# Layer 1's attention: 279 of the 512-column products of keys, values and queries given as two of 256 columns

## The diff under test

`wide_product` gives one 512-column product as two of 256 columns each, with the same stationary operand, as long as a counter is over zero. The counter is set from the table `HALVED` at the end of each step for the products after it. The table's 64 entries sum to 279. Which bank is written, the order of the groups and all waits are as before.

```diff
-            ins = pe.matmul(self.values_bank(i) if kv else self.bank[0], hs[:, part, at:at + P], self.Wkv[ws][:, h, w], start=(k == 0), stop=(k == 2))
+            ins = self.wide_product(self.values_bank(i) if kv else self.bank[0], hs[:, part, at:at + P], self.Wkv[ws][:, h, w], k)
         ins.then_inc(S["c_V" if kv else "c_K"], 1)
+
+    def wide_product(self, out, stationary, moving, k):
+
+        widths = 2 if self.halved > 0 else 1
+        self.halved -= 1
+        w = moving.shape[-1] // widths
+        for x in range(widths):
+            ins = self.pe.matmul(out[:, x * w:(x + 1) * w], stationary, moving[:, x * w:(x + 1) * w],
+                                 start=(k == 0 and x == 0), stop=(k == 2), skip_group_check=True)
+        return ins
...
-            ins = pe.matmul(self.bank[2], self.Wq[ws][:, j // PH, (j % PH) * P:(j % PH + 1) * P], hs[:, part, :], start=(k == 0),
-                            stop=(k == 2))
+            ins = self.wide_product(self.bank[2], self.Wq[ws][:, j // PH, (j % PH) * P:(j % PH + 1) * P], hs[:, part, :], k)
         ins.then_inc(S["c_Q"], 1)
...
+    HALVED = (0, 0, 3, 9, 9, 9, 9, 5, 9, 0, 9, 0, 9, 9, 9, 5,
+              9, 5, 1, 5, 1, 5, 1, 1, 1, 5, 1, 3, 7, 9, 9, 9,
+              1, 3, 9, 0, 0, 0, 0, 0, 9, 0, 9, 0, 9, 9, 9, 5,
+              9, 1, 1, 9, 1, 5, 1, 1, 1, 9, 1, 7, 1, 3, 0, 0)
+
     def l1_tensor(self):
...
+        self.halved = 0
...
             self.intra_tensor(i)
+            self.halved = self.HALVED[i + 1] if known(i + 1) else 0
             if i < 8:
                 self.queries_block(1, i)
```

## What the kernel has to compute

```python
x = x + gate0 * L0_attention(modulated_norm(x))
x = x + gate0b * L0_experts(modulated_norm(x))
h = layernorm(x) * (1 + ca) + sa
Q, K, V = h @ Wq + bq, h @ Wk + bk, h @ Wv + bv      # 128 -> 16 heads x 64
Q, K = relu(Q), relu(K)
# with c = cos(pi t / 2T), s = sin(pi t / 2T) of the token's place t
S_cos += (K*c) outer V ; S_sin += (K*s) outer V      # running sums over tokens
num = (Q*c) @ S_cos + (Q*s) @ S_sin ; den = the same with V = 1
x = x + gate1 * ((num / max(den, 1e-6)) @ Wo + bo)
x = x + gate1b * L1_experts(modulated_norm(x))
```

## The kernel as it stood

| | |
|---|---|
| median of 3 runs | 846.57 us (842.71 to 848.76) |
| profiled execution | 841.48 us |
| its span | 840.2 us |
| granted TensorE clock, mean | 0.982 |
| TensorE busy | 790.9 us (94%), 13678 products |
| weight loads busy | 690.1 us (82%), 13678 loads |
| VectorE, ScalarE, GpSimd busy | 604.1, 434.4 and 395.2 us |
| share of TensorE in the chain that ended last | 76% |

### One profiled run, no edit

How to read it: one execution, slowest core, us unless ns; L and a number is a source line. 1 busy time by engine, 2 the same in 40 slices (tenths; PEclk the granted TensorE clock), 3 DMA queues, 4 the chain that set the end, 5 groups by cost and what they waited for, 6 DMA issues and landing times.

```text
span 840.2 us, 32365 instructions
## 1 busy us (share of the span) xinstructions
PE 790.9 (94%) x13678; PEld 690.1 (82%) x13678; DVE 604.1 (72%) x1779; ACT 434.4 (52%) x942; POOL 395.2 (47%) x399
## 2 busy tenths in 40 slices
PE   6999985599997899999999999999999999989998
PEld 5767765599996688888888888888898888879887
DVE  7898886467555776675777786786867777768865
ACT  6556623445444756566566465574665554523321
POOL 5358886426464735643646646447433533400000
PEclk9999996799999999999999999999999999999999
DMA  9814140224413000000100100200000000048751
GB/s 294 270 45 183 37 144 14 76 76 133 129 50 110 27 4 4 28 4 4 53 4 4 28 4 3 55 4 3 4 3 4 4 3 4 3 88 159 146 116 39
DMA packets 67903, 49.65 MB, mean 59 GB/s; under 512 B 5343, under 2 KB 62774, under 8 KB 67376
## 3 DMA queue, kind: packets, MB, share of 16 engines
q1 hardware_dynamic: 64288, 42.41, 18.7%
q0 software_dynamic: 3328, 5.16, 1.9%
q10 hardware_dynamic: 144, 0.02, 0.0%
HBM read 33.20 MB, written 16.10 MB: 59 GB/s over the span
## 4 chain that ended last, share of the span: by engine, by line
PE 76%; POOL 7%; DVE 7%; issue 5%; ACT 3%; DMA 2%; SPq 0%; DVEq 0%; POOLq 0%; ACTq 0%
PE psum L1599 11%; PE psum L1704 7%; PE psum L1755 7%; PE psum L1729 7%; PE psum L2388 6%; PE psum L1283 6%; POOL disp L312 5%; PE psum L1634 5%; PE psum L1666 5%; PE psum L2406 4%; PE psum L1744 4%; PE psum L1646 3%; PE psum L1617 3%; PE psum L1318 3%; POOL sb_l_y L231 2%
## 5 line engine op out<-in xcount | busy, mean ns | idle before, releaser
L2287 POOL TENSOR_TENSOR sb_a_qr<-sb_h,sb_a_csq 128x512 f32<-128x512 f32 x64 | 81.0, 1287 | 91.9 <-PE psum L1729 88.1
L1599 PE MATMUL psum<-sb_wkv,sb_a_hs 128*128 128x512 f32 x384 | 122.2, 426 | 1.7 <-ACT sb_a_hs L2075 0.7
L2287 POOL TENSOR_TENSOR sb_a_qr<-sb_a_qp,sb_a_csq 128x512 f32<-128x512 f32 (+1 forms) x64 | 72.2, 1150 | 95.7 <-PE psum L1729 95.7
L1883 ACT ACTIVATE sb_a_vr<-sb_a_va,sb_consts 128x520 f32<-128x520 f32 x128 | 86.6, 726 | 14.5 <-DVE sb_a_va L2145 14.2
L312 POOL DMA_INDIRECT disp<-sb_h,sb_slot x64 | 68.1, 1065 | 25.4 <-issue 16.9
L1599 PEld LDWEIGHTS psum<-sb_wkv,sb_a_hs 128*128 128x128 f32 x384 | 63.6, 190 | 13.8 <-issue 1.2
L1729 PE MATMUL psum<-sb_a_vr,sb_a_kb 64*64 64x130 f32 x1920 | 70.7, 272 | 0.9 <-issue 0.9
L1704 PE MATMUL psum<-sb_a_mid,sb_a_qr 64*64 64x65 f32 x2048 | 70.9, 218 | 0.0
L2166 DVE TENSOR_TENSOR sb_a_mid<-psum,sb_a_state 128x130 f32<-128x130 f32 x112 | 47.4, 423 | 26.2 <-PE psum L1729 26.2
L1220 POOL DMA_INDIRECT chosen<-sb_m_h3t,sb_e_row x40 | 39.3, 983 | 56.6 <-ACTq L1396 41.9
L2145 DVE TENSOR_TENSOR sb_a_va<-psum,sb_rows 128x512 f32<-128x512 f32 x64 | 44.0, 688 | 30.4 <-PE psum L1599 30.4
(11 more groups left out here) (290 smaller groups left out, 1972.2 us busy)
## 6 DMA issues: line engine op xcount, KB each, us to landing
sb_h<-turned SPq DMA_DIRECT2D x32, 256.0 KB, 5.5
sb_e_w<-in_w SPq DMA_DIRECT2D x24, 256.0 KB, 3.4
chosen<-sb_empty SPq DMA_DIRECT2D x8, 512.0 KB, 6.0
sb_a_g<-chosen SPq DMA_DIRECT2D x12, 256.0 KB, 3.2
disp<-sb_empty SPq DMA_DIRECT2D x4, 650.0 KB, 10.0
sb_e_x<-disp SPq DMA_DIRECT2D x7, 325.0 KB, 5.2
sb_a_wo<-in_wo SPq DMA_DIRECT2D x4, 512.0 KB, 4.1
out<-sb_x SPq DMA_DIRECT2D x7, 256.0 KB, 4.4
```

The costliest lines, as they stand in the source:

```text
L1599: ins = pe.matmul(self.values_bank(i) if kv else self.bank[0], hs[:, part, at:at + P], self.Wkv[ws][:, h, w], start=(k == 0), stop=(k == 2))
L1883: ins = act.activation(self.Vr[i % 2][:, :, k, :], self.Va[i % 3][:], ACT.Copy, scale=self.c[("cos1", "sin1")[k]][:, n:n + 1])
L2287: ins = g.tensor_tensor(self.Qr[i % 2][:, k, :, t], qp, rows(self.csQ[:, k, c * P + t.start:(c + 1) * P], PH), ALU.mult)
```

## A guess before measuring

TensorE was taken to bound layer 1's attention; 279 added products at 20 to 33 ns give 5.6 to 9.2 us, taken as 7, less a little for the before median of 846.57 us: 853 us, range 847 to 861.

## On the chip

Change in run time: +1.9%.

| | before | after |
|---|---|---|
| median of 10 runs each | 845.66 us (842.58 to 849.91) | 861.64 us (858.97 to 866.96) |
| profiled execution, its span | 841.48, 840.2 us | 867.95, 866.6 us |
| products of TensorE, busy | 13678, 790.9 us | 13953, 801.8 us |
| from the first scores to the last product inside a tile | 461.8 us | 481.0 us |

The ratio is 1.0194, interval 1.0164 to 1.0224: 16 us slower. 275 products more are there, not 279, since the last steps have fewer products than their entries of the table. The two profiled executions lie further apart than the medians, 26.5 us: the one before was faster than all ten of its runs, the one after slower than all of its own. Of the difference of the two spans 4.5 us lie ahead of layer 1's attention, where the two kernels have the same code, 19.2 us in it and 2.7 us behind it.

A forecast was written before the change was run, and what follows sets the result against it.

The forecast's parts named there:

- TensorE bounds the stretch: Layer 1's attention: TensorE busy 59.6 and 60.00 us of 60, so a nanosecond added to a product nearly always lengthens the end.
- an added product costs 20 to 33 ns: Halved 512-column products, layer 1's attention: 279 added products at 20 to 33 ns, 5.6 to 9.2 us, some 98% on the path.
- a 320-column row of another stage: Experts' products of 320 columns: 21 take 3.34 us, 159 ns each, 26 ns of it beside the columns.
- if halves share the 20 ns, 846 us: Case for the halved products: no time is lost if both halves share the 20 ns beyond columns, 846 us.
- the loads set no higher floor: Added weight loads of the halves: products with own loads take 100 or 110 ns, both under 127 ns.
- The rows of 100 ns for 16 columns and 110 ns for 128: Profile rows: eight 16-column products with own 128 x 128 loads, 0.80 us; four transposes, 0.44 us.
- The rival of 160 ns a half: Load cannot hide behind 107 ns of columns: 279 x 85 ns = 24 us, 870 us; slower by over 1%: 0.36.
- what matters is the fixed cost of one more product: Halved products: the same columns stream, so only the fixed cost of 279 more products and loads counts, 5.6 to 9.2 us.

## Looking back

### Why the prediction was wrong

The prediction was 853 us, within 847 to 861; the change measured 861.64 us against 845.66, 16 us slower where 7 were forecast. That it would be slower was forecast from a price of the added products that is not there, so the direction came out right by luck; the mechanism that is there was missing from the sum.

**The main cause.** TensorE's code comes in packets of 256 instructions over an instruction DMA queue, and in layer 1's attention TensorE runs through its dense groups of 64x64 products faster than the next packet comes. 275 more products and loads changed where in a step the packets end. In the kernel before they ended, in most steps, where no pause followed; in the changed one, in 14 of the 64 steps, 224 to 250 instructions into the dense part, and TensorE stood still 0.9 to 2.2 us each time. With all the others, these pauses sum to 23.2 us against 5.7; that 17.5 us covers nearly all of the 19.2 us by which the attention grew between the two traces, and the medians differ by 16 us. It was shown from both sides. With the same 275 halves shared out over the steps in another way the kernel took 847.46 us, as before the change (ratio 1.0012, 0.9988 to 1.0037), and in a third way 891.67 us, with 48.4 us of pauses. With no product halved but two idle instructions in place of each added pair it took 860.06 us. With no product halved and 128 idle instructions ahead of layer 1 it took 893.38 us, and with 256, one whole packet, the pauses went back to 7.5 us and the attention to 463.8 us against 461.8 (the total, 862.27 us, has the idle instructions ahead of it, by which the attention begins 18 us later).

**That TensorE bounds the stretch: right.** It was busy 60.00 and 59.60 us of 60 in two stretches before, and its pauses went on to the end: 42.7 us more of them in the slowest table went with 44.4 us more time.

**That an added product costs 20 to 33 ns, 5.6 to 9.2 us in all: wrong, the only term of the sum.** The prediction took what three 512-column products need beyond their columns (235 ns each, 213 ns by the clock) for a fixed price of each product, and backed it with a 320-column row of another stage. Six halves took 0.70 to 0.71 us, as three whole products did: 118 ns against 235, so what a whole pays beyond its columns is shared by its halves. With the pauses taken off, the attention took 0.9 to 1.7 us longer in the three kernels with 275 halves than in the kernel before, and 0.3 us longer with idle instructions in their place. The prediction had named this case ("if halves share the 20 ns, 846 us") and left it just outside its range. This error alone would have made the forecast too high, not too low. By the Trainium skill, page "TensorE: Matmul & The Clock Gate", section "Back-to-back issue gap", 256 columns take 262 cycles and 512 take 518, so two halves cost 6 cycles more, an estimate of 2.5 ns; the trace agrees as far as its 0.01 us goes. For the length of a whole the two differ: 518 cycles would be 216 ns, and the trace has 235 ns.

**That the loads set no higher floor: right.** The rows of 100 ns for 16 columns and 110 ns for 128 said so, and a half of 118 ns with its own 128x128 load confirms it. The rival of 160 ns a half is out.

**That "what matters is the fixed cost of one more product", and nothing else: wrong, and the step that put the time outside the range.** The fetching of the code stood in the sum at nothing, without a reason; it came to 17.5 us of pauses. The sum counted durations of instructions and not the instructions. The profile before already had the sign: 2.8 us of TensorE's idle time in the attention were put down to "issue", up to 0.9 us at once inside groups of equal products where nothing was to be waited for, and the page of the profile has 109 instruction packets. By the Trainium skill, page "Runtime: NRT & Kernel Launch", section "Instruction fetch mechanics", instructions come in blocks of 256 and crossing a block is mostly hidden. The traces agree with the block size, and with "mostly" in the kernel before (5.7 us of pauses); in the slowest of the three ways to share out the halves 48.4 us were not hidden.

**What stays open.** The pauses over 0.5 us end 2.1 to 2.9 us after the packet's transfer begins, and 320 dense instructions take 2.92 us (0.62, 0.94, 0.89 and 0.47 us for the four groups), so 256 of them last some 2.3 us: a packet that starts when the dense part is under way comes too late for a place in its middle. Steps with an output projection ahead of the dense part escape: in the seven traces together (the two kernels and the five experiments) 137 packets end at places 200 to 260 of a step, and TensorE pauses over 0.5 us at 63 of the 67 in steps without a projection and at none of the 70 in steps with one. The packet's start goes with it: by the median it comes 1.0 us after the dense part began in the steps without a projection, and 2.1 us before in the steps with one. What makes the packet start, 0.5 to 5.5 us after the block ahead of it began where a pause over 0.5 us follows, was not tried. Of the 19.2 us some 1.7 us are not in the pauses.

### What to carry to other kernels

Where an engine is full and its idle time reads "issue" in the middle of a group of equal instructions, count its instructions: if the numbers of those at which it pauses differ by multiples of 256, the code stream is the limit there, and any edit that adds or drops instructions, even a free one, can move the time by whole per cents (here 847 to 892 us for the same work and the same number of instructions). Judge such an edit only with the places in view, and look for a loop whose instruction count is near a multiple of a block, as here two steps with 768: it holds a good place, or a bad one, for many rounds. A table or an order tuned by times alone is tuned to one count of instructions ahead of it: here 128 more, half a block, ahead of an unchanged attention took it from 461.8 to 501.9 us.

### What the runs showed of the hardware that was not expected

- An idle instruction (a wait that is already met) is not cheap in a row of its own: 128 of them ahead of layer 0's experts and 128 at the kernel's start lengthened two waits from 6.9 and 6.6 us to 14.7 and 17.8 us, 19.0 us for 256. Spread in fours of waits between the attention's wide products, 550 of them cost nothing that shows (860.06 us with them, 861.64 with halves).
- Halving a 512-column product, with a second load of the same weights, is nearly free in time: 0.71 us for three wholes and for six halves, and at most 1.7 us of the stretch for all 275.
- The pauses last up to 2.2 us at TensorE's full clock, and the granted clock stays at 1.00 through them: it is 1.00 from 280 to 740 us and from there to the attention's end in the changed kernel.
- A block of TensorE's code was never run sooner than 2.1 us after the start of its own packet, whose transfer took 0.9 to 1.5 us, in 645 blocks of seven traces.
